# One exponential per image in place of two in the first attention of a vision tower

### Which function is being tuned?

```
scores = jnp.einsum('bhid,bhjd->bhij', qh, qh) / math.sqrt(E)
same = (bkt[:, :, :, None] == bkt[:, :, None, :]).astype(scores.dtype)
att = jax.nn.softmax(scores * (C - 2.0 + same), axis=-1)
out = jnp.einsum('bhij,bhjd->bhid', att, vh)
```

### Which lines change?

Each image's two exponentials over two banks become one over four banks. It waits for all four GpSimd operations of the image. It stands where the second of the two stood; TensorE's `weighted` counts two exponentials for a pair in place of four.

```diff
                 def weighted(s, d, im):
 
                     c, par = s.i + d, s.mod(d, 2)
-                    pe.wait_ge(sem("exp"), 4 * c + (2 * im + 2))
+                    pe.wait_ge(sem("exp"), 2 * c + (im + 1))
...
-                def exponentials(s, im, x):
+                def exponentials(s, im):
                     i, p = s.i, scr[s.mod(0, 2)][im]
-                    act.wait_ge(sem("sub"), 8 * i + (4 * im + 2 * x + 2))
-                    fn(p[:, 2 * x:2 * x + 2, :], p[:, 2 * x:2 * x + 2, :], ACT.Exp,
-                       scale=scale).then_inc(sem("exp"), 1)
+                    act.wait_ge(sem("sub"), 8 * i + (4 * im + 4))
+                    fn(p[:], p[:], ACT.Exp, scale=scale).then_inc(sem("exp"), 1)
...
                 def step(s):
-                    if s.has(0):
-                        exponentials(s, 0, 0)
                     if s.has(2):
                         with_bias(s)
                     if s.has(1):
...
                     if s.has(4):
                         square(s)
                     if s.has(0):
-                        exponentials(s, 0, 1)
+                        exponentials(s, 0)
                     if s.has(1):
                         same(s, 1, 1, 1)
...
                     if s.has(2):
                         same(s, 2, 0, 0)
-                    if s.has(0):
-                        exponentials(s, 1, 0)
                     if s.has(2):
                         same(s, 2, 0, 1)
                     if s.has(0):
...
                     if s.has(2):
                         same(s, 2, 0, 2)
                     if s.has(0):
-                        exponentials(s, 1, 1)
+                        exponentials(s, 1)
                     if s.has(2):
                         same(s, 2, 0, 3)
```

### What did one profiled run look like?

The page is one execution under the profiler, slowest core; times in us unless marked ns, Lnnn a source line. Parts: engine busy times, 40 slices in busy tenths (PEclk is TensorE's granted clock), DMA queues, the critical chain, the costliest instruction groups (busy, mean ns, idle before and its releaser), DMA issues. The chain is left out here.

```text
span 4305.1 us, 98116 instructions
## 1 busy us (share of the span) xinstructions
PE 3483.8 (81%) x33444; PEld 2271.1 (53%) x33445; DVE 1979.1 (46%) x3568; ACT 1607.4 (37%) x2680; POOL 1531.7 (36%) x2755
## 2 busy tenths in 40 slices
PE   1999996998888888889769999999995800299996
PEld 1888883544444444445435555555563800177762
DVE  6333334555555555555434444444552420144445
ACT  2000003555555555555425555555552000144441
POOL 0111112555555555555512222222223037533331
PEclk5555556788878789877769999999997555699995
DMA  5210102333333333333301111111112633211116
GB/s 199 100 50 33 50 17 64 109 119 113 116 118 111 107 117 115 114 118 107 108 24 56 55 55 56 56 55 56 55 58 63 207 117 97 71 52 51 51 48 206
DMA packets 276301, 373.94 MB, mean 87 GB/s; under 512 B 68612, under 2 KB 190935, under 8 KB 274577
## 3 DMA queue, kind: packets, MB, share of 16 engines
q1 hardware_dynamic: 258289, 316.92, 23.8%
q0 software_dynamic: 13952, 33.79, 2.3%
q10 hardware_dynamic: 3744, 18.44, 1.1%
HBM read 292.46 MB, written 76.31 MB: 86 GB/s over the span
## 5 line engine op out<-in xcount | busy, mean ns | idle before, releaser
L940 POOL TENSOR_TENSOR lsh_scr<-lsh_scr,lsh_nmb 128x507 f32<-128x507 f32 x512 | 584.2, 1173 | 273.0 <-DMA lsh_nmb<-maxima 272.7
L1395 DVE TENSOR_REDUCE att_nmx<-att_s 128x6 f32<-128x1014 f32 x256 | 311.4, 1216 | 420.4 <-PE att_s L1164 420.4
L354 PE MATMUL tok_pst<-tok_xi 128*128 128x128 f32 x1690 | 422.8, 437 | 31.3 <-DVE tok_xi L324 16.7
L354 PEld LDWEIGHTS tok_pst<-tok_xi 128*128 128x128 f32 x1690 | 373.1, 329 | 70.0 <-issue 53.9
L838 DVE SCALAR_TENSOR_TENSOR lsh_scr<-lsh_fac,lsh_s 128x2028 f32<-128x2028 bf16 x128 | 290.2, 2267 | 207.8 <-PE lsh_s L589 207.8
L760 ACT ACTIVATE lsh_fac<-lsh_f,lsh_col 128x507 bf16<-128x507 f32 x512 | 349.6, 683 | 85.6 <-PE lsh_f L602 82.9
L744 ACT ACTIVATE lsh_scr<-lsh_scr 128x1014 f32<-128x1014 f32 x256 | 267.7, 1046 | 288.5 <-POOL lsh_scr L940 288.4
L1310 ACT ACTIVATE att_prob<-att_s 128x1014 f32<-128x1014 f32 x256 | 260.1, 1016 | 212.2 <-PE att_s L1164 210.9
L846 DVE TENSOR_REDUCE lsh_nm<-lsh_scr 128x12 f32<-128x2028 f32 x128 | 289.2, 2260 | 0.2
L1821 POOL DMA_INDIRECT expert_rows<-moe_ys,moe_ids x176 | 170.1, 967 | 288.3 <-DVE moe_ys L1929 286.7
L1841 PE MATMUL moe_x<-ident,moe_xs 128*128 128x128 f32 x176 | 48.6, 276 | 274.8 <-DMA moe_xs<-t_sorted 274.7
(11 more groups left out here) (254 smaller groups left out, 7598.4 us busy)
## 6 DMA issues: line engine op xcount, KB each, us to landing
lsh_nmb<-maxima SPq DMA_DIRECT2D x128, 676.0 KB, 4.2
lsh_nmb<-maxima SPq DMA_DIRECT2D x256, 169.0 KB, 4.5
att_rsb<-deviations SPq DMA_DIRECT2D x71, 338.0 KB, 3.3
att_rb<-reciprocals SPq DMA_DIRECT2D x64, 338.0 KB
tok_xi<-in_xblk SPq DMA_DIRECT2D x14, 896.0 KB, 4.8
t_sorted<-tok_sq ACTq DMA_DIRECT2D x22, 516.0 KB, 16.2
moe_xs<-t_sorted SPq DMA_DIRECT2D x176, 64.5 KB
tok_xi<-in_ximg SPq DMA_DIRECT2D x8, 1352.0 KB, 17.7
```

The source lines that it names most:

```text
L354: nc.tensor.matmul(acc, w[:, s, :], x, start=s == 0, stop=False)
L940: nc.gpsimd.tensor_tensor(v, v, nmb[im][:, :, j, :], ALU.add).then_inc(sem("sub"), 1)
L1395: nc.vector.tensor_reduce(nmx[im][:, :, 32 * j + D:32 * j + D + 33:32].rearrange("p x j -> p j x"), ps_s[:, j:j + 2, 0:3 * T].rearrange("p ...
```

### What were the times without the change?

| | before |
|---|---|
| median of 3 runs | 4293.99 us |
| profiled execution, device time | 4307.16 us |
| its span in the trace | 4305.1 us |
| TensorE matmul busy, share of the span | 81% |
| VectorE busy | 46% |
| ScalarE busy | 37% |
| GpSimd busy | 36% |
| mean granted TensorE clock | 0.775 |

### Faster or slower?

The edit cost 0.93% of the run time.

The changed kernel takes 4325.56 us (median of 4 runs, 4309.30 to 4343.82) against 4287.11 us for the kernel before beside it (4264.06 to 4301.99). The ratio is 1.0093, interval 1.0052 to 1.0135: slower by some 38 us. In a later set, with 6 runs against 29, it was 1.0114 (1.0085 to 1.0142). Ratios and their 95% intervals are from fast runs alone, and here and in the experiments they differ from the quotient of the two medians by up to a quarter of a per cent, so both are given where it matters.

A forecast was written before the change was run, and what follows sets the result against it. A ring across the engines, not ScalarE's busy time, was taken to bound the first attention's 64 steps. 64 x (0.135 + 0.18) = 20 us lost, taken as 16 after slack, gave 4310 us, range 4287 to 4332.

The forecast's parts named there:

- the class given 0.36: Whole kernel: the changed kernel would be slower by over 0.5%, with chance 0.36.
- The ring: First attention: GpSimd's subtractions, exponentials, bucket tests, TensorE's wait and VectorE's products bound each of 64 steps; test 0.27 us later.
- The term that was too small: First attention, ScalarE: four-bank exponential takes 1.77 us, pitch about 1.66 against 1.87 for two; image 0's bucket test 0.27 later.
- the fixed cost saved: First attention, ScalarE: merging an image's two exponentials saves some 0.2 us per image.
- The shares of the steps: First attention's 64 steps: half lose 0.27 us, a quarter 0.72 where biases come late, a quarter nothing where TensorE is slow.
- The slack taken off: Slack elsewhere takes up some of the first attention's 20 us loss, leaving 16.
- Image 1: First attention: image 1's subtractions are long done, and its later bucket test has the slack.
- The rival: First attention: biases 0.9 us earlier, TensorE pauses less, keeps its higher clock; end near 4275 us; no chance of its own.

### Why was the prediction right in its range and short in its size?

The prediction said 4310 us (4287 to 4332), a loss of 16 us, and gave most of its chances, 0.52, to a move within 0.5%. Measured were 4325.56 us and a loss of 0.93%, 38 us. The time lay in the range and the direction was the likelier one outside 0.5%, but the outcome was the class given 0.36, and the size was less than half of what came.

The outcome has two causes, and the runs do not tell which is the larger. One is the late start of image 0's exponential, which had run under GpSimd's subtractions: with one exponential for each image but TensorE's program as before, the kernel took 4303.25 us against 4281.49, 0.69% (0.39 to 0.98) or 29 us by the ratio and 22 by the medians. The other is a move of TensorE's code, which slows the second attention: from its first reciprocal to its last that takes 1060 to 1065 us in the three profiles with TensorE's new program and 1039 to 1042 in the five with the old one. In the times this is 30 us between the medians of the changed kernel and of the one with TensorE's old program (4332.86 and 4303.25), 19 us by the ratios (1.14% less 0.69%), and with the old exponentials and TensorE's new program 20 us over the kernel before by the medians, 0.22% (-0.08 to 0.52) by the ratio. That the time still lay in the range is in part luck: one of the two causes had no place in the prediction.

- *The ring.* The prediction said that GpSimd's subtractions, the exponential, the bucket test and TensorE's wait for it bound the steps, and that the exponential's first half had been free under the subtractions. That was right. From the subtractions' start to the bucket test it was 6.00 us before and 6.38 after, and the high-clock step went from about 20.3 to about 20.7 us. With image 0 alone merged the kernel took 0.53% more (0.23 to 0.84); with image 0's two exponentials unmerged but both held back to the last subtraction, 0.41% more (0.17 to 0.65), and the short steps were 20.7 us in both.
- *The term that was too small.* The pitch of the four-bank exponential (from its start to that of the next operation) was put at 1.66 us and measured 1.80, so the delay was 0.38 us and not 0.27. The two short ones had 1.89 us together, so the fixed cost saved was 0.09 us and not 0.2. The 1.66 came from 0.36 us a bank, the difference between an exponential of two banks and the bucket test of one, an operation of another input memory and output type. The exponential itself gives (1889 - 1046) / 1014 = 0.83 ns an element, 0.42 us a bank. The Trainium skill, in "What ACT_TABLE_LOAD costs" of the page "ScalarE: Activation LUTs", states 0.833 ns an element and a fixed part of 186 ns with immediate scale and bias; by that an estimate for 2028 elements is 1875 ns, and the trace agrees with 1889. The prediction gave 0.27 us to half of the 64 steps, 0.72 to a quarter and nothing to the rest; with 0.38 and 0.72 + 0.14 = 0.86 in their place the sum makes 64 x (0.19 + 0.215) = 26 us, between the 22 and the 29 measured. The shares of the steps were guesses, and what the late start costs in the slower steps was not measured, so that agreement is no proof of the sum.
- *The slack taken off.* The prediction had 20 us from that sum and took off 4 for slack elsewhere; the runs show nothing that calls for it.
- *Image 1.* The prediction gave the bucket test behind image 1's exponential slack, and that was right: with both images merged and TensorE's old program VectorE came to wait for the test 48.0 us in 44 steps between 900 and 2050 us, and for the scores 49.8 us less.
- *The rival.* It had TensorE hold its higher clock for more steps and the kernel end near 4275 us. The clock did rise, to 0.88 in place of 0.81 from 1300 to 1700 us, and many steps of 24.0 us became steps of 22.0 to 23.0. But TensorE waited 41.5 us longer for the bucket tests between 900 and 2050 us, and the times were longer all the same.
- *What was not in it at all.* Every term lay in the first attention. The diff's other line, TensorE's wait with another expression, was taken as free. It made TensorE's program 12 instructions shorter, and in the second attention, with the same source, a second pause of 1.6 to 2.3 us followed the first of some 3.4 at each of 7 turns of the loop. With the old exponentials and only that wait changed, the pauses were there (14 and 1064.8 us); with the new exponential and the old wait they were gone (7 and 1038.9 us).

One pair of profiles would have misled. In it the first attention took as long as before and all of the growth lay in the second, so that the exponential looked free. The first attention scatters: it took 1359.7, 1382.5 and 1392.5 us in three profiles with the early exponential and 1373.6 to 1397.7 in five with the late one. A cost of 22 to 29 us shows only in the length of a step and in the times of many runs.

### What carries over to other kernels?

Before two operations are merged, ask what the first of them was doing: if it filled a time in which its engine waited anyway for the second's input, the merged one pays for it after the last input has come, whatever fixed cost it saves. Take the duration of a larger tile from two sizes of the same operation with the same memories and types, not from another operation. When a change touches a wait's arithmetic in a looped program, compare the stages behind it too: the code has moved, and one kernel with the old expression and a doubled count tells that effect from the intended one.

### What did the runs show of the hardware?

The 7 second pauses sum to 13.4 us, and the stage grew by 22.6, nearly all of it in the 7 steps at the turns (139.4 to 161.6 us, the rest 899.8 to 900.2). In the 2 us behind each of the 7 second pauses the granted clock was 0.50, where behind the one pause of the kernel before it was anything from 0.50 to 0.88. That the lower clock makes up the rest was not tried.
